# One block of instructions instead of two: attention and experts of a fused layer without a barrier between them

## The edit

Both functions are now called with the same Block, opened once, so that each engine's experts' body follows its attention's body without a drain and a barrier. The tiles are still given out in two sets that take the same addresses. The order of the attention's tiles is changed: `woT`, `wob`, `half` and `exp_first` come last. In the experts' body SyncE waits for `valued` to reach `NQ` before it loads `b13`. Nothing is computed otherwise than before.

```diff
--- before.py
+++ after.py
@@ -414,16 +414,12 @@
         def attention(block, sba):
             x_sb = x2
             wo_raw = xf[:, :, 0:D]
-            woT = sba("woT", [P, DK, D])
-            wob = sba("wob", [S, D])
             b1r, b3r = xf[0:NE, 0, D:D + P], xf[0:NE, 1, D:D + P]
             ctx_sb = sba("ctx_sb", [KP, 2, KT, D])
             mask_sb = sba("mask_sb", [S, 2, SK])
             vaug = sba("vaug", [KP, 2, KT, HEADS, VC])
             kT = sba("kT", [P, 2, DK, SK])
             qT = sba("qT", [P, 2, DK, 2, S])
-            half = sba("half", [P, 2])
-            exp_first = sba("exp_first", [P, 1])
             z = sba("z", [S, RING, SK])
             zmax = sba("zmax", [S, RING])
             pT = sba("pT", [KP, RING, KT * S])
@@ -432,6 +428,10 @@
             att = sba("att", [S, D])
             attT = sba("attT", [P, DK, S])
             prj = sba("prj", [S, D])
+            woT = sba("woT", [P, DK, D])
+            wob = sba("wob", [S, D])
+            half = sba("half", [P, 2])
+            exp_first = sba("exp_first", [P, 1])
 
             @block.sync
             def _(sp):
@@ -1107,6 +1107,7 @@
 
             @block.sync
             def _(sp):
+                sp.wait_ge(valued, NQ)
                 sp.dma_start(b13[:, :, 0:INTER], b1.rearrange("(o e) i -> o e i", o=1).to_broadcast([P, E, INTER])).then_inc(scale_in, 16)
                 sp.dma_start(b13[:, :, INTER:2 * INTER], b3.rearrange("(o e) i -> o e i", o=1).to_broadcast([P, E, INTER])).then_inc(scale_in, 16)
 
@@ -1447,10 +1448,11 @@
                         nc.vector.scalar_tensor_tensor(x2[:, b, :], rows[:, r * B + b, :], gate[:, b, r:r + 1],
                                                        x2[:, b, :], ALU.mult, ALU.add).then_inc(summed, 1)
 
+        block = st.enter_context(nc.Block())
         with ExitStack() as own_tiles:
-            attention(own_tiles.enter_context(nc.Block()), lambda n, s, d=F32: own_tiles.enter_context(nc.sbuf_tensor(n, s, d)))
+            attention(block, lambda n, s, d=F32: own_tiles.enter_context(nc.sbuf_tensor(n, s, d)))
         with ExitStack() as own_tiles:
-            experts(own_tiles.enter_context(nc.Block()), lambda n, s, d=F32: own_tiles.enter_context(nc.sbuf_tensor(n, s, d)))
+            experts(block, lambda n, s, d=F32: own_tiles.enter_context(nc.sbuf_tensor(n, s, d)))
 
 
 # ---- launch: one core; inputs and outputs as the reference has them ----
```

## The computation

```
x: 8 x 112 x 256, ctx: 8 x 375 x 256, mask: 8 x 1 x 112 x 375
x = x + relu(softmax(heads(layernorm(x)) . heads(ctx)^T + mask) . heads(ctx) @ wo_w.T + wo_b)   # 16 heads of 16
t = layernorm(x)                                   # 896 tokens
scores = softmax(t @ gw + gb)                      # 32 experts in 8 groups
keep 4 groups (sum of their two best), in them the 4 best experts; their scores are the weights
y = sum over chosen e of weight * ((silu(t @ w1[e] + b1[e]) * (t @ w3[e] + b3[e])) @ w2[e] + b2[e])
z = (silu(t @ sw1 + sb1) * (t @ sw3 + sb3)) @ sw2 + sb2   # shared expert, 2 x 128 wide
out = x + y + z
```

## Baseline

| | us |
|---|---|
| median of 3 runs | 332.6 |
| lowest and highest | 331.38 and 333.27 |
| the profiled execution | 333.38 |
| its span, first to last instruction | 331.6 |
| busy: TensorE, VectorE, ScalarE, GpSimd | 296.2, 203.1, 158.4, 157.1 |
| granted TensorE clock, mean | 0.954 |
| last value product of the attention ends | 145.8 |
| barrier between the parts released | 159.4 to 159.6 |
| first expert block starts on TensorE | 197.7 |

### Its profile

The page is one execution under the profiler, slowest core; times in us unless marked ns, Lnnn a source line. Parts: engine busy times, 40 slices in busy tenths (PEclk is TensorE's granted clock), DMA queues, the critical chain, the costliest instruction groups (busy, mean ns, idle before and its releaser), DMA issues.

```text
span 331.6 us, 7300 instructions
## 1 busy us (share of the span) xinstructions
PE 296.2 (89%) x2311; PEld 208.0 (63%) x2311; DVE 203.1 (61%) x745; ACT 158.4 (48%) x429; POOL 157.1 (47%) x222
## 2 busy tenths in 40 slices
PE   7898999999999999995689927999999999999696
PEld 3566666666666766763345514777778877876364
DVE  2899775555594789874495031468876666666242
ACT  5565666666666576651411001345556665554001
POOL 7666445353534354417534750065555555555300
PEclk9999999999999999998599985899999999999959
DMA  7999596949791930003593432745555555542795
GB/s 198 219 160 307 141 309 199 306 133 306 220 341 37 334 97 0 2 8 95 179 386 117 129 101 61 96 143 161 159 161 158 161 156 158 153 156 79 213 253 153
DMA packets 56941, 55.92 MB, mean 169 GB/s; under 512 B 19165, under 2 KB 49386, under 8 KB 56394
## 3 DMA queue, kind: packets, MB, share of 16 engines
q1 hardware_dynamic: 52538, 43.94, 49.3%
q0 software_dynamic: 4368, 11.52, 10.4%
HBM read 35.03 MB, written 20.41 MB: 167 GB/s over the span
## 4 chain that ended last, share of the span: by engine, by line
PE 35%; DVE 6%; issue 3%; DMA 3%; DVEq 3%; ACT 1%; SPq 0%
PE ps L1225 16%; PE ps L1240 7%; PE ps L1217 4%; PE ps L1280 3%; DVEq L1392 3%; PE ps L1234 2%; DMA b<-expert_out 2%; PE ps L1267 1%; DVE x L1397 1%; DMA expert_out<-hs,to 1%; DVE hs L1348 1%; ACT xgT L1304 1%; DVE hb L1431 0%; DVE best L289 0%; ACT sg L1314 0%
## 5 line engine op out<-in xcount | busy, mean ns | idle before, releaser
L558 POOL TENSOR_SCALAR z<-z,zmax 112x375 f32<-112x375 f32 x96 | 55.7, 595 | 68.6 <-DVE zmax L906 68.6
L1157 POOL DMA_INDIRECT expert_out<-hs,to x59 | 56.8, 962 | 57.4 <-DVE hs L1403 35.2
L906 DVE CUSTOM_DVE_ANT_0 z<-ps,mask_sb 112x375 f32<-112x375 f32 x128 | 62.4, 544 | 33.7 <-PE ps L668 33.3
L803 ACT ACTIVATE pT<-ps 125x336 f32<-125x336 f32 x128 | 50.8, 448 | 39.1 <-PE ps L618 38.8
L1225 PE MATMUL ps<-w,xgT 128*128 x236 | 64.7, 398 | 3.5 <-ACT xgT L1304 3.5
L618 PE MATMUL ps<-ident,z 112*125 112x112 f32 x384 | 56.6, 283 | 0.2 <-ACT pT L803 0.2
L618 PEld LDWEIGHTS ps<-ident,z 112*125 112x125 f32 x384 | 47.3, 188 | 14.9 <-ACT pT L803 7.3
L1225 PEld LDWEIGHTS ps<-w,xgT 128*128 128x128 f32 x236 | 43.3, 196 | 14.8 <-issue 9.9
L1431 DVE TENSOR_TENSOR hb<-ps,b 128x256 f32<-128x256 f32 x59 | 25.0, 425 | 41.4 <-PE ps L1225 39.2
L402 POOL DMA_INDIRECT expert_rows<-normed,slots x32 | 30.4, 950 | 26.7 <-DVE normed L376 14.9
L1320 ACT COPY hs<-ps 128x128 f32<-128x128 f32 x59 | 15.6, 265 | 46.2 <-PE ps L1234 46.2
(11 more groups left out here) (207 smaller groups left out, 358.2 us busy)
## 6 DMA issues: line engine op xcount, KB each, us to landing
xg<-expert_rows SPq DMA_DIRECT2D x59, 128.0 KB, 2.3
expert_rows<-zero SPq DMA_DIRECT2D x14, 512.0 KB, 9.7
w2s<-in_L_ffn_w SPq DMA_DIRECT2D x2, 2048.0 KB, 9.0
b<-in_L_ffn_b SPq DMA_DIRECT2D x2, 2048.0 KB, 13.2
ctx_sb<-in_ctx SPq DMA_DIRECT2D x8, 336.0 KB
b<-expert_out SPq DMA_DIRECT2D x6, 448.0 KB, 7.2
mask_sb<-in_mask_Bx1xSxS_ff SPq DMA_DIRECT2D x8, 164.1 KB, 2.5
expert_out<-hs,to POOLq DMA_INDIRECT x59, 2.8
```

Of the source, the lines that this page charges most:

```text
L558: pool.tensor_scalar(z[:, n % RING, :], z[:, n % RING, :], -1.0, zmax[:, n % RING:n % RING + 1], ALU.mult, ALU.add).then_inc(by_pool, 1)
L803: nc.scalar.activation(pT[:, n % RING, :], ps[0:KP, T_BANK + at % 2, 0:KT * S], ACT.Exp).then_inc(ring_read, 1)
L906: nc.vector.tensor_tensor_reduce(out=z[:, n % RING, :], in0=ps[0:S, S_BANK + j, 0:SK], in1=mask_sb[:, b % 2, :], scale=-1.0, scalar=BIG, o ...
L1157: pool.indirect_dma_start(ys, bass.IndirectOffsetOnAxis(ap=to[:, j:j + 1], axis=0), y_sb[:, j % 4, :], None).then_inc(y_sent[j % 4], 16)
```

## On the chip

Change in run time: -1.6%.

The changed kernel takes 326.96 us (median of 4 runs, 326.79 to 328.56) against 332.67 for the kernel before, a ratio of 0.9844 with a 95% interval of 0.9809 to 0.9879. Timed once more beside the kernel before (e9_again), it was 327.19 against 332.31, ratio 0.9864 (0.9830 to 0.9898). The gain is 5.1 to 5.7 us; 5.1 were forecast. The profiled execution took 327.03 with a span of 325.3.

The account below looks back on a forecast made before the run. GpSimd's scatters and drain alone hold the barrier between attention and experts. 5.08 gained, nothing given back: 333.38 profiled becomes 328.3, less 0.8 between profiled run and median gives 327.5 us; range 325.4 to 330.2.

Parts of the forecast that it names:

- The barrier: Between attention and experts: without it TensorE starts the last image's transposes at 154.58 instead of 159.66, 5.08 us earlier.
- VectorE's constants: At the seam: three small constants move up and stay hidden beside transposes and copy; cost nothing, uncovered about half a microsecond.
- GpSimd: Scatters 9 to 16 start 2.7 earlier without the drain; not late for the second half's slots at 172.0, idling about 4.4.
- The bias load: SyncE issues it at about 145.9 instead of 160.05; effect taken as zero, between -0.2 and +0.5 us.
- The second body of code: Each engine enters the experts' code without a barrier; crossing taken as zero, upper end a fetch of 2.3, two 4.6.
- The clock: TensorE's clock at the seam: if it still falls near the same work, all moves by 5.08; 2 us more slow costs nothing.
- Rival (a): Clock stays full across the seam; logits save 0.5, transposes 0.3: 0.8 more gained, 326.7 us; chance 0.15.
- Rival (d): Clock luck at the experts' start: slow stretch gone, 323.1 us, or one or two blocks longer, 329; chance 0.08, half each way.
- (c): Behind the seam the clock's slow stretch lasts over 11.8 in dense work: slower than before, 333.6 to 334.6 us; chance 0.03.
- (e): Entering the second body costs TensorE or VectorE a code fetch: 2.3 to 4.6 given back, 329.8 to 332.1 us; chance 0.06.
- (f): Something other than the barrier holds TensorE at the seam, or the runtime keeps the order: no gain, 332.6 us; chance 0.03.
- (b): Clock falls later, while TensorE waits for the selection, slowing the second sixteen shared products by 1.8: 328.5 us; chance 0.10.

Follow-up runs that it names:

- e9_again: The changed kernel, unaltered, timed and profiled once more beside the kernel before: 327.19 us against 332.31, ratio 0.9864.
- e1: The kernel before, barrier kept, with 4 instead of 8 of GpSimd's early scatters ahead of it: 328.41 us against 332.60.
- e2: The kernel before, barrier kept, with 12 instead of 8 of GpSimd's early scatters ahead of it: 337.71 us, ratio 1.0138.
- e5: The changed kernel with TensorE alone held at the seam until the first eight scatters landed, and the bias load issued after that wait: 332.17 us.
- e4: The changed kernel with the bias load waiting for the last image's normed rows instead of the last value product: 328.32 us.
- e7: The changed kernel with one unread 512-column matmul in the wait ahead of the attention's last small logits: 329.10 us.
- e3: The changed kernel with TensorE alone held at the seam until the first eight scatters landed, bias load still early: 334.97 us.
- e6: The changed kernel with six unread 512-column matmuls ahead of TensorE's 15 register loads: 330.68 us.

## Afterwards

### Why the prediction held, step by step

1. The barrier, 5.08 forecast. Measured 5.08 at the seam, 5.23 at the first block. e1 and e2 show that it is GpSimd's lateness: the wait follows its work at the rate of its scatters. e5 shows that TensorE's wait is what it costs. A barrier at which nobody is late cost 0.27.
2. VectorE's constants: hidden, as forecast. They run from 154.51 on, beside the transposes.
3. GpSimd: the slots' scatter was forecast for 172.0 with 4.4 of idle time. It came at 171.90 with 4.40.
4. The bias load: issued at 145.88 (145.9 forecast), no effect on the time, by e4 and e5. The step's reason was incomplete. I bounded its effect on the scatters by the duration of GpSimd's instruction, 0.94 with and without the load. That row tells of the issue; the landing moved from 1.8 to 5.2 behind it. The conclusion stood only on the other half of the sentence, that nobody reads the rows before 178.
5. Tile order: nothing seen that could be laid to it; no run changed it alone.
6. The second body of code: 0.06 from VectorE's rows to TensorE's matmul. No fetch shows. The rule of the Trainium skill (Runtime: NRT & Kernel Launch, Instruction fetch mechanics) that a taken branch away from the fetched pages stalls isn't contradicted, but this crossing pays nothing visible.

The clock: the forecast took the fall to stay near the same work, and it did in the profiled execution (154.96 against 154.86). The stretch was 6.8 long, all of it in work, where it had been 10.2 with 4.8 of it idle in front of the transposes. Of the shared products' time 1.9 more was slow, within the 2 that I had taken as free, and it used up the slack of 1.04: the first sixteen ended at 165.25, the ranks began at 165.29. Rival (a) got a small part there: the two transposes ran at full rate, 0.41 for 0.61; the logits did not. In e9_again they did as well, 0.58 for 0.95, and the stretch behind the seam is 37.48 there, against 37.86 and 38.05: with both, (a) is worth 0.57 and not the 0.8 of the forecast. So which of the two comes about is the execution's luck, and it is worth 0.4.

The Trainium skill (TensorE: Matmul & The Clock Gate, Part 1) says that the gate follows how busy TensorE has been recently, and that the half rate is the default and what comes behind idle time. The rows show the fall with TensorE recorded as busy for 0.93 of the slice 153 to 154 and 0.79 of the next, behind twelve products of 32 columns, and e7 removes it by one wide matmul. So the recorded busy share did not tell here that the clock would fall.

The forecast of 327.5 against 326.96 and 327.19 is off by 0.3 to 0.5. The step that made the gain has the size forecast, so this is not luck. In the profiled pair the span fell by 6.3 (to 325.3, where 326.5 was forecast), 1.07 more than the 5.23 by which the first block came earlier. That is the tail (1.88 shorter) less the blocks (0.81 longer). The kernel before had a slow stretch of 6.8 in its tail, and its result loads landed later (7.2 against 6.6 us, median of the wide ones). Nothing in the change touches them, and the tail is 22.6 to 24.2 in all other profiles, e1 and e2 with their barriers among them; six of these have a slow stretch of 3.4 in the tail, the others none. So I take it for luck of that execution; how much of it is the clock and how much the transfers was not separated. Rival (d) had named this kind of luck, but at the start of the blocks and not in the tail.

Rivals (c), (e) and (f) did not come about. (b) is real but was not what the changed kernel did in its two profiles. Its price was too low: I had taken the 3.55 of the slow stretch that lay on the shared products, for 1.8, and in e7 it lasted 6.8 and cost 2.8 on the second sixteen.

### What to carry over

The barrier here cost the lateness of its last engine and 0.27 us, so look at each engine's drain. A smaller share of GpSimd's work ahead of it brought nearly as much as taking it away. When a shift has passed through, look at once for the next idle stretch on the same chain: here the register loads and the sparse start behind them were worth 6.3 us, more than the barrier. Work that is moved beside a large transfer can keep its issue time and still land later; judge it by who waits for the landing.

### What the hardware did that I had not expected

- TensorE's clock fell behind thin work, not only behind long idle time: at 154.96 in the changed kernel and at 109.2 to 109.5 in four of the thirteen profiles, each time behind 12 to 16 products of 32 columns. TensorE was recorded as busy for 0.93 of 153 to 154 in the changed kernel, and for 0.93 and 1.00 of 107 to 108 and 108 to 109 in e4_late_bias. The fall at 109 made the attention of e4_late_bias 1.6 us longer. A fall into slack cost nothing, one onto the path 2.8 (e7).
- The same code has its fall at different places in different executions: at 154.96 for 6.8 us in one profile of the changed kernel, at 156.7 for 3.4 in the other.
- The eighth scatter from GpSimd landed 1.8 us behind the end of its instruction at a DMA share of 0.30 (e5), and 5.2 behind it beside two loads of 2 MB, at a share of 0.94 (e3). The instruction took 0.94 in both.
- Fifteen register loads of a word, with the two instructions that belong to each, took TensorE's sequencer 10.1 us (from 182.1) and VectorE's 10.3 (from 175.7), 0.7 each. In the loop they cost nothing visible on TensorE; the fourteen on VectorE made the blocks 3.8 longer (113.26 against 109.42), 0.27 each.
- Matmuls put in only to keep TensorE busy hold up the register loads behind them: 3.3 us for six of 512 columns in float32, 0.55 each (e6).
